# Adding the causal mask on TensorE instead of multiplying it in on GpSimd

### What does this kernel compute?

```python
xn = layernorm(x)
Q, K, V = xn @ qw, xn @ kw, xn @ vw          # heads of 64; rope on Q and K
score = Q @ K.T / 32 - 1e10 * (1 - tril(ones))
s = (softmax(score) @ V) merged @ ow
vals, sel = top_k(xn @ Wg.T, 2); w = softmax(vals)
g = silu(sum over the two of w * (xn @ We[e].T + be[e]))
return x + s * g
```

### What does the change do?

PE adds the mask to the scores before the exponential. Two constant 128x128 tiles are made on DVE at the start: `low` is 60000 where a key lies after the query and 0 elsewhere, `big` is -60000 on the diagonal. In a diagonal step each of the two score matmuls is left open, and a matmul of `big` with `low` over 128 columns adds -3.6e9 to the masked scores in PSUM. POOL's multiplication is gone, with the semaphore that PE waited for before the PV matmul; `tri` stays for the routing.

```diff
+        low = sbt("low", [128, 128], F16)
+        big = sbt("big", [128, 128], F16)
...
         def gpsimd_prog(e):
...
             for kind, j in plan:
-                if kind == "score":
-                    u, hu, qg, kc = steps[j]
-                    if kc < 4 * qg:
-                        continue
-                    w0 = first_col(qg, kc)
-                    ex = pair(expb[j % 3], w0, w0 + 128)
-                    e.wait_ge(s_ex, j + 1)
-                    e.tensor_mul(ex, ex, tri[:, :].unsqueeze(1).broadcast_to(
-                        [128, 2, 128])).then_inc(s_mk)
-                elif kind == "begin":
+                if kind == "begin":
...
         def vector_prog(e):
             e.memset(ones16[:, :], 1.0).then_inc(s_one)
             e.wait_ge(scst, 48)
+            e.tensor_scalar(low[:, :], tri[:, :], -60000.0, 60000.0,
+                            op0=ALU.mult, op1=ALU.add)
+            e.tensor_scalar(big[:, :], idn[:, :], -60000.0, None,
+                            op0=ALU.mult).then_inc(s_low)
...
         def tensor_prog(e):
...
+            e.wait_ge(s_low, 1)
             for kind, j in plan:
                 if kind == "score":
...
                             qT[b][:, qg * 512 + w0:(qg + 1) * 512],
-                            start=True, stop=True)
+                            start=True, stop=kc < 4 * qg)
+                    if kc >= 4 * qg:
+                        for p2 in range(2):
+                            mi = e.matmul(
+                                PS[:, 512 * p2 + w0:512 * p2 + w0 + 128],
+                                big[:, :], low[:, :],
+                                start=False, stop=True)
                     mi.then_inc(s_sc)
                 elif kind == "pv":
...
                     e.wait_ge(s_ex, j + 1)
-                    if kc >= 4 * qg:
-                        e.wait_ge(s_mk, diag[j + 1])
```

More of the change, by code:

```diff
@@ L188, in build_nc @@
             "s_pj", "s_pje", "s_von", "s_rv", "s_rq", "s_rp", "s_rk",
-            "s_kz0", "s_kz", "s_sc", "s_ex", "s_mk", "s_pv", "s_pve",
+            "s_kz0", "s_kz", "s_sc", "s_ex", "s_low", "s_pv", "s_pve",
             "s_ln", "s_rb", "s_att", "s_cmb", "s_silu", "s_om", "s_ot",
@@ L198, in build_nc @@
          s_pj, s_pje, s_von, s_rv, s_rq, s_rp, s_rk,
-         s_kz0, s_kz, s_sc, s_ex, s_mk, s_pv, s_pve,
+         s_kz0, s_kz, s_sc, s_ex, s_low, s_pv, s_pve,
          s_ln, s_rb, s_att, s_cmb, s_silu, s_om, s_ot,
@@ L228, in build_nc @@
         N = len(steps)
-        diag = [0]
-        for (u, hu, qg, kc) in steps:
-            diag.append(diag[-1] + (1 if kc >= 4 * qg else 0))
         last_step = {st[0]: n for n, st in enumerate(steps)}
```

### What does the profiler show before the change?

One profiled execution on the slowest core, in us unless ns is written; L12 is line 12 of the kernel. 1 busy time (PEld: TensorE's weight loads), 2 busy tenths in 40 slices (PEclk: granted clock), 3 DMA queues, 4 the chain that ended last, 5 costly groups with the idle time before them and its releaser, 6 DMA issues.

```text
span 2216.4 us, 26367 instructions; the slowest of 8 cores (2178.1 to 2216.4 us)
## 1 busy us (share of the span) xinstructions
PE 1469.4 (66%) x6890; PEld 605.1 (27%) x6890; DVE 860.9 (39%) x1301; ACT 927.6 (42%) x1387; POOL 690.7 (31%) x711
## 2 busy tenths in 40 slices
PE   0233468777778700057779889889988578655769
PEld 0111423323233300022233333333333123211224
DVE  1666345555556530011223322322332355453216
ACT  0655022121212200058876555545645455456850
POOL 1110037777888880011221110110111333232110
PEclk9999999998898955578989999999999788866889
DMA  5322024444443459921134553453443865453017
GB/s 173 100 100 82 11 78 142 146 136 139 144 161 130 153 122 154 151 47 43 48 73 138 150 126 115 136 141 112 134 139 100 295 193 184 155 185 113 14 45 247
DMA packets 252026, 280.17 MB, mean 126 GB/s; under 512 B 154640, under 2 KB 187408, under 8 KB 251872
## 3 DMA queue, kind: packets, MB, share of 16 engines
q1 hardware_dynamic: 210976, 178.04, 28.2%
q0 software_dynamic: 40912, 100.43, 16.6%
HBM read 138.90 MB, written 120.91 MB: 117 GB/s over the span
## 4 chain that ended last, share of the span: by engine, by line
PE 34%; DVE 18%; issue 18%; DMA 10%; ACT 10%; SPq 6%; POOL 3%; DVEq 0%; POOLq 0%; ACTq 0%
PE PC L1082 10%; PE PV L1122 7%; ACT AR L970 6%; PE PC L1172 5%; DMA AR<-c_sin 5%; PE PA L1103 4%; PE PB L1103 4%; SPq L360 3%; DVE AR L796 2%; DVE AR L794 2%; DVE AR L795 2%; DVE AR L803 2%; DMA y_sp<-AR 2%; POOL AR L546 2%; DVE m L582 1%
## 5 line engine op out<-in xcount | busy, mean ns | idle before, releaser
L1122 PE MATMUL PV<-AR 128*128 128x512 f16 (+3 forms) x1280 | 372.0, 375 | 211.3 <-POOL AR L546 160.0
L970 ACT ACTIVATE AR<-PA 128x1024 f16<-128x1024 f32 x320 | 299.5, 936 | 386.2 <-PE PA L1103 378.6
L546 POOL TENSOR_TENSOR AR<-AR,tri 128x256 f16<-128x256 f16 x256 | 176.4, 700 | 815.8 <-ACT AR L970 813.9
L970 ACT ACTIVATE AR<-PB 128x1024 f16<-128x1024 f32 (+1 forms) x320 | 271.9, 850 | 219.2 <-PE PB L1103 197.4
L1082 PE MATMUL PC<-wcol,AR 128*128 x1136 | 269.7, 392 | 23.2 <-issue 11.6
L1103 PE MATMUL PA<-AR 128*128 128x512 f16 (+1 forms) x640 | 194.6, 388 | 133.6 <-DMA AR<-q_sp 52.0
L850 DVE COPY AR<-PC 128x512 f32<-128x512 f32 x142 | 97.0, 690 | 354.9 <-PE PC L1082 265.0
L1122 PEld LDWEIGHTS PV<-AR 128*128 128x128 f16 x1280 | 121.7, 103 | 379.1 <-issue 289.7
L1065 PE MATMUL PC<-AR 128*128 128x512 f16 x512 | 205.1, 401 | 0.0
L1103 PE MATMUL PB<-AR 128*128 128x512 f16 (+2 forms) x640 | 179.7, 365 | 11.1 <-ACT AR L970 10.7
L1061 PE MATMUL PA<-AR 128*128 128x512 f16 x256 | 112.5, 439 | 103.0 <-ACT AR L949 99.5
(11 more groups left out here) (143 smaller groups left out, 1978.1 us busy)
## 6 DMA issues: line engine op xcount, KB each, us to landing
y_sp<-AR SPq DMA_DIRECT2D x71, 512.0 KB, 3.5
wcol<-we POOLq DMA_DIRECT2D x16, 1024.0 KB, 75.5
out_c<-AR SPq DMA_DIRECT2D x32, 512.0 KB
v_sp<-AR POOLq DMA_DIRECT2D x32, 384.0 KB, 4.9
AR<-v_sp SPq DMA_DIRECT2D x16, 768.0 KB, 6.0
AR<-x_c POOLq DMA_DIRECT2D x32, 256.0 KB, 3.0
xn_sp<-AR SPq DMA_DIRECT2D x32, 256.0 KB, 2.5
AR<-xn_sp SPq DMA_DIRECT2D x32, 256.0 KB, 3.1
```

Source lines behind the costliest of these rows:

```text
L546: e.tensor_mul(ex, ex, tri[:, :].unsqueeze(1).broadcast_to([128, 2, 128])).then_inc(s_mk)
L970: e.activation(pair(expb[j % 3], w0, 512), pair(PS, w0, 512), AF.Exp, scale=SC).then_inc(s_ex)
L1122: mi = e.matmul(PV2[:, 512 * p2 + w0:512 * p2 + 512], vS[b][:, kc * VP + p2 * 64: kc * VP + p2 * 64 + 128], expb[j % 3][:, 512 * p2 + w0:5 ...
```

### How fast was the old version?

| | |
|---|---|
| median time, 3 runs | 2226.09 us (2218.32 to 2296.25) |
| profiled execution, its time | 2218.01 us |
| span of its slowest core, of its fastest | 2216.4 us, 2178.1 us |
| PE busy | 1469.4 us (66%) |
| ACT busy | 927.6 us (42%) |
| DVE busy | 860.9 us (39%) |
| POOL busy | 690.7 us (31%) |
| mask on POOL (L546), 256 times | 176.4 us, 700 ns each |
| idle of PE before PV matmuls (L1122), ended by the mask | 160.0 us |

### What happened to the run time?

Run time went down by 5.5%.

| | before | after |
|---|---|---|
| median time, 3 runs | 2226.09 us | 2096.09 us (2094.7 to 2105.68) |
| span of the slowest core in the profile | 2216.4 us | 2094.5 us |
| PE busy | 1469.4 us | 1477.4 us |
| POOL busy | 690.7 us | 508.0 us |

The kernel after takes 0.9445 of the time of before (95% interval 0.937 to 0.952). One run of the kernel before, 2296.25 us, fell into a slower state that this program shows in some executions, and the ratio leaves it out, so it isn't the quotient of the two medians.

The account below looks back on a forecast made before the run. Bounds taken: POOL's pause at the start of the key steps, then ACT over four heads, then PE from 1140 us. Terms minus 124, plus 25, minus 20, plus 25, stated as minus 94 to 105, gave 2124 us, between 2090 and 2168.

Parts of the forecast that it names:

- minus 124 for the pause: Start of key steps: without POOL in the path, attention can start at about 835 instead of 959 us, minus 124.
- plus 25 for shared DMA engines: K, Q and V loads share DMA engines with the weights; 23 to 41 us of DMA work delays weights or heads.
- minus 20 for the other waits for the mask: Other POOL waits, 36 us of the 160.0, mostly become shorter waits for the exponentials: minus 20.
- plus 25 for PE: Two 128-column matmuls per diagonal step, 256 steps: at most 69 us; about 0.15 us each where PE or ACT is full.
- to 105: Upper end of the forecast's stated sum for the whole kernel, minus 94 to 105, so about 2124 us.
- The way to slower: Transposing loads starve behind weights, the 124 us become DMA waits, PE pays 69 less 36: about 2259 us; slower 0.02.

### Why was the prediction right, and where its sum was off?

The forecast was 2124 us (2090 to 2168), 102 us less; measured were 2096.09 us, 130 us less. Direction, range and main cause were right, but the measured time lies only 6 us above the range's lower end. The forecast's four terms (minus 124 for the pause, plus 25 for shared DMA engines, minus 20 for the other waits for the mask, plus 25 for PE) add up to minus 94, or 2132 us; no term stands behind its "to 105".

**The main cause, as predicted.** Three quarters of the gain come from a pause of POOL that PE no longer waits for, and one quarter from where the mask is computed. POOL issues the 16 loads of the expert weights ahead of its first mask; in the kernel before it issued 15 in 13.47 us and the 16th 125.8 us later, and the first PV matmul waited 124.4 us for the mask behind it. From 900 to 960 us PE, ACT and DVE did nothing at all.

```profile
819.10 13.47 POOL L521 DMA_DIRECT2D wcol<-we  x15
958.41 0.88 POOL L521 DMA_DIRECT2D wcol<-we  x1 [125.84 <-issue]
959.30 1.92 POOL L546 TENSOR_TENSOR AR<-AR,tri 128x256 f16<-128x256 f16 x3
```

With the mask left on POOL and only the 16th load moved to a later step, the kernel took 2121.59 us (0.9513 of before, against 0.9445 with the mask on PE). With the mask on PE and the pause put back before the first PV matmul, it took 2201.43 us. From the first score matmul to the last output matmul the mean core took 1372.3 us before, 1272.2 with the load moved, 1342.0 with the pause put back and 1237.8 after: the pause is worth 100.1 of 134.5 us with the mask on POOL, and 104.2 with it on PE. The forecast of 124 us from the first score to the first PV matmul measured 122.4.

What POOL waits for is not in the trace. The 15th load, issued at 831.6 us, landed 126.3 us later, and the 16th went out 0.5 us after that; it is so on all eight cores. Moved to a later step, when the others had landed, the 16th went out without a pause. So POOL seems to wait until all it has issued has landed. A limit that lets the next load go with each landing doesn't fit, as the trace has the first load landed at 840.1 us. Both are argued, not shown. The Trainium skill ("DMA: Bandwidth & Descriptors", "Issuing engines are not separate DMA queues") says that the time a sequencer takes to initiate a DMA is usually small against the DMA itself. For 15 loads this trace agrees, at 0.9 us each against 21.0 to 126.3 us to landing; for the 16th it doesn't, as POOL stood 125.8 us ahead of it.

**Giving back about 25 us to shared DMA engines: right in size, by another way.** The forecast took the DMA work of attention, 23 to 41 us, for time lost. The first four head pairs now run while the weights load, and the stage from the first PV to the first expert matmul took 212.3 us, against 190.3 with the pause put back and all else the same: 22 us. But the trace has the loss in one wait, set by the order of SP's list, and that it comes to nearly the 25 us is luck. On the slowest core the stores of attention output (L399) stood on that list behind a key load that held it for 11.20 us, a query load for 19.89 us and a V load; in the kernel before, after the weights had landed, such a key and query load held it for 1.87 and 2.10 us.

```profile
895.25 11.20 SPq L339 DMA_TRANSPOSE AR<-k_sp  x1
906.54 19.89 SPq L346 DMA_TRANSPOSE AR<-q_sp  x1
926.48 0.57 SPq L349 DMA_DIRECT2D AR<-v_sp  x1
927.14 23.17 SPq L399 DMA_DIRECT2D at_sp<-AR  x4
```

By the code DVE may not write the next block of output until such a store has landed, and PE may not start the next PV block until DVE has emptied PV2 (same core; idle before in brackets):

```profile
946.87 0.69 DVE L836 TENSOR_TENSOR AR<-AR 128x512 f16<-128x512 f32 x1 [31.29 <-DMA at_sp<-AR]
...
949.33 1.01 PE L1121 MATMUL PV<-AR 128*128 128x512 f16 x2 [19.93 <-DVE AR L828]
```

Each core of the kernel after has such a wait of PE, 17.7 to 27.8 us, 22.2 on the mean core. With the mask left on POOL and the last load moved each has one too, 17.5 to 27.7 us; with the pause put back, and in the kernel before, no core has one in this stage. That the sharing costs 22 us, at this wait, is shown; that moving those stores to another queue would win it back wasn't tried.

**The step that failed: the price of the mask itself.** The forecast took 20 us off for POOL's other mask waits, supposing that they would partly become waits for exponentials, and added 25 us for PE's matmuls: plus 5 in all. Measured is minus 34.4 (with the mask on POOL but no pause 1272.2 us from the first score to the last output matmul, against 1237.8 after), or minus 30.3 with the pause kept in both. Both terms were mis-sized.

- PE's part, forecast at 25 us, cost about 6 us in the two long stages, as they show when the 512 matmuls are left out (537.4 against 533.6 us among the expert tiles; 401.1 against 398.8 from there to the last PV, not clear of noise). The forecast worked from 0.27 us for a pair, a duration; the next matmul starts 0.11 us after a pair does, 28 us over 256 steps. That the rest of these 28 us is hidden where PE waits for ACT anyway is argued. The Trainium skill ("TensorE: Matmul & The Clock Gate", "Back-to-back issue gap") gives a spacing of about 56 ns isolated and about 81 ns in streams with weight loads for 128 columns; the 0.11 us for two here agrees with the first, though each of the two has a weight load of its own.
- POOL's part, forecast at 20 us, came back whole. Besides the pause PE had waited for masks 160.0 - 124.4 = 36 us in 56 waits, and those are gone: after the change no PV matmul waits for a step's exponential in their place, and the score matmuls' waits for one only went from 35.2 to 41.0 us (PA, slowest cores). Adding back the 6 us that PE now pays, the mask on POOL had cost about 40 us; with the mask on POOL and no pause PE's waits for it were 31.5 to 45.9 us on the eight cores, 38.9 on the mean. Among the expert tiles it was the detour itself, 12.5 us in 28 waits of at most 0.5 us, in a stage that PE fills. From there to the last PV it was 17.2 us in 14 waits, and 11 of them in two that came of POOL's order, where masks stood behind gathers. In one of these the mask starts as soon as the last of a run of gathers is issued, while PE sits 5.00 us (in the other 5.99):

```profile
1911.26 0.99 POOL L531 DMA_INDIRECT AR<-y_sp,pos2i  x1 [0.30 <-issue]
1912.27 1.91 POOL L546 TENSOR_TENSOR AR<-AR,tri 128x256 f16<-128x256 f16 x3
1913.10 1.01 PE L1122 MATMUL PV<-AR 128*128 128x512 f16 x2 [5.00 <-POOL AR L546]
```

In this last stretch TensorE's granted clock rose as well, from 0.80 to 0.82 on the mean core, so how much of the 14.0 us that it gained (415.1 to 401.1) came of the waits and how much of the clock isn't shown.

**The way to slower did not happen.** The forecast feared that the transposing loads of keys and queries would starve behind the weights. They did slow down, from a median of about 4.3 to about 24 us from issue to landing, but the steps of one head pair take about 49 us (196.6 over four) and the next pair is loaded ahead, so the stage lost 22 us and not 124.

The mean core gained 134.5 us in the key steps and the median time 130: the slowest core is another one in each profile, and its first score came at 833.0 us before (core 0) and 846.4 us after (core 4).

### What carries over to other kernels?

Look at the longest single wait before the total: 124.4 of 160.0 us were one wait, and it belonged to what stood ahead of the mask on POOL's list, not to the mask. Before moving work between engines, ask what the engine's list holds ahead of that work; here moving one load down the list, with the mask left alone, gave about three quarters of the gain. When loads begin to share the DMA engines with others, look for stores that stand behind them on the same list: the whole 22 us given back here were one wait for such a store. And price an added matmul by the distance between starts, and then only where PE has no wait that hides it.

### What did the runs show of the hardware?

- POOL issued 15 loads of 1 MB at about 0.9 us each and then stood 112.1 to 132.4 us (the eight cores of the kernel before) until the 16th went out, about 0.5 us after the 15th had landed; with attention running beside the loads it stood 121.5 to 141.7 us (the eight cores of the kernel after).
- A transposing load of 128 columns of keys or queries took a median of 4.2 to 6.1 us from issue to landing alone, and 23.5 to 24.6 us beside the weight loads; a 128 KB store went from 1.8 to 6.5 us.
- A pair of 128-column matmuls among 512-column ones put off the next matmul by 0.11 us at a granted clock of 1.00, while its duration was 0.28 us.
